# Key parts of the projection in token order, turned by DMA transposes, instead of PE turns

**Profile.** How to read it: one execution, slowest core, us unless ns; L and a number is a source line. 1 busy time by engine, 2 the same in 40 slices (tenths; PEclk the granted TensorE clock), 3 DMA queues, 4 the chain that set the end, 5 groups by cost and what they waited for, 6 DMA issues and landing times.

```text
span 295.6 us, 6420 instructions; the slowest of 8 cores (293.8 to 295.6 us)
## 1 busy us (share of the span) xinstructions
PE 266.6 (90%) x2581; PEld 204.7 (69%) x2581; DVE 258.6 (87%) x425; ACT 211.6 (72%) x203; POOL 210.6 (71%) x167
## 2 busy tenths in 40 slices
PE   6789889999999997987788888888888899999996
PEld 6677878888888885644455555555555798888885
DVE  4599999999989889999899999999999997786631
ACT  3653454344454359899989999999999897866631
POOL 8569835777767679889978888888888994342221
PEclk9999999999999999999899999999999999999999
DMA  5999863444457644697849694544400009996000
GB/s 140 283 356 293 142 139 82 106 110 106 109 124 127 124 109 93 68 155 130 196 128 219 164 213 87 83 85 87 83 4 2 0 22 260 333 354 238 1 1 18
DMA packets 22476, 39.73 MB, mean 134 GB/s; under 512 B 4205, under 2 KB 16958, under 8 KB 21822
## 3 DMA queue, kind: packets, MB, share of 16 engines
q1 hardware_dynamic: 14336, 32.02, 45.2%
q10 hardware_dynamic: 8110, 7.29, 10.2%
HBM read 29.17 MB, written 8.32 MB: 127 GB/s over the span
## 4 chain that ended last, share of the span: by engine, by line
DVE 46%; PE 40%; ACT 5%; POOL 3%; DMA 2%; issue 2%; SPq 1%; DVEq 0%; ACTq 0%
DVE s L1175 30%; PE pacc L1029 5%; PE pt L790 4%; ACT e L643 4%; PE pk L86 3%; PE pgu L86 3%; PE pgu L88 3%; PE pk L87 2%; PE pgu L87 2%; DMA vT<-in_ctx 2%; PE pk L88 2%; PE pv L86 2%; PE pv L87 2%; PE pv L88 2%; DVE kint L1099 2%; DVE ctx_lo L1056 2%
## 5 line engine op out<-in xcount | busy, mean ns | idle before, releaser
L1175 DVE TENSOR_SCALAR_CACHE_REDUCE s<-ps 128x1024 f32<-128x1024 f32 (+2 forms) x112 | 117.0, 1107 | 2.1 <-PE ps L868 1.9
L522 POOL TENSOR_SCALAR pT<-words 128x2048 bf16<-128x2048 uint8 (+1 forms) x56 | 87.3, 1577 | 8.9 <-ACT words L650 5.8
L643 ACT ACTIVATE e<-s,bias,sq 128x6404 uint8<-128x6404 f32 x15 | 86.0, 5731 | 1.1
L868 PE MATMUL ps<-kT,qT 128*128 128x512 bf16 (+2 forms) x208 | 62.8, 378 | 11.4 <-DVE s L1175 7.6
L565 ACT ACTIVATE vT<-pv,bv 128x512 f32<-128x512 f32 (+1 forms) x25 | 15.6, 674 | 42.8 <-PE pv L88 42.8
L464 POOL TENSOR_TENSOR kr<-kq 128x1024 f32<-128x1024 f32 (+1 forms) x13 | 24.3, 1870 | 26.2 <-DVE kq L1104 26.1
L86 PE MATMUL pk<-wkv_hi,ctx_hi 128*128 128x256 f32 x94 | 30.4, 323 | 5.9 <-DVE kint L1099 4.2
L868 PEld LDWEIGHTS ps<-kT,qT 128*128 128x128 bf16 x208 | 14.0, 98 | 28.7 <-DVE s L1175 25.1
L913 PEld LDWEIGHTS po<-v,pT 128*128 128x128 bf16 (+1 forms) x832 | 26.4, 96 | 9.3 <-POOL pT L522 6.1
L549 POOL TENSOR_TENSOR act_in<-gu,share 128x256 f32<-128x256 f32 (+1 forms) x17 | 11.6, 680 | 25.6 <-PE pat L1019 20.7
L896 PEld LDWEIGHTS pw<-ident,e 128*128 128x128 f32 x184 | 23.3, 144 | 9.2 <-issue 1.6
(11 more groups left out here) (203 smaller groups left out, 633.2 us busy)
## 6 DMA issues: line engine op xcount, KB each, us to landing
w<-in_experts SPq DMA_DIRECT2D x16, 768.0 KB, 11.2
kT<-kT_parts SPq DMA_DIRECT2D x13, 600.4 KB, 6.6
vT<-in_ctx SPq DMA_DIRECT2D x11, 512.0 KB, 11.5
kT_parts<-turned ACTq DMA_DIRECT2D x11, 384.0 KB, 6.8
kT_parts<-turned ACTq DMA_DIRECT2D x11, 240.0 KB, 4.9
kT<-turned SPq DMA_DIRECT2D x36, 48.0 KB, 4.3
wkv<-in_Wkv SPq DMA_DIRECT2D x2, 256.0 KB, 6.0
vT<-in_ctx SPq DMA_DIRECT2D x2, 256.0 KB, 5.5
```

The lines of the kernel that those rows point to most:

```text
L522: nc.gpsimd.tensor_scalar(*unpacking(u % 2, g), 1.0, 0.0, ALU.mult, ALU.add).then_inc(unpacked, 1)
L643: nc.scalar.activation(e8[:, u % 2, :], s[:, u % 2, :], ACT.Exp, bias=bias[:, u % 2:u % 2 + 1], scale=sq[:, u:u + 1], accum_out=sums[:, u: ...
L868: mm = nc.tensor.matmul(ps[:, piece_buffer(u, c), b - a:b - a + m], qT[:, u, :], kT[:, u % NEAR, b:b + m], start=True, stop=True)
L1175: nc.vector.tensor_scalar(s[:, j, a:a + w], ps[:, piece_buffer(u, c), 0:w], 1.0, None, ALU.mult, ALU.max, accum_out=smax[:, j, c:c + 1]).t ...
```

**Old kernel.**

| | before |
|---|---|
| median of 3 runs | 298.61 us (297.84 to 310.72) |
| the profiled execution | 297.37 us, span of its slowest core 295.6 us (cores 293.8 to 295.6) |
| busy over the span | PE 266.6 us, VectorE (DVE) 258.6, ScalarE (ACT) 211.6, GpSimd (POOL) 210.6 |
| busy in 53.00:61.00 | PE 8.00 of 8.00, DVE 7.79, ACT 3.55, POOL 5.92 |
| busy in 93.00:101.00 | PE 8.00 of 8.00, DVE 7.16, ACT 3.12, POOL 5.55 |
| chain that ended last, by line | DVE s<-ps 30%, PE pt (the turns of the keys) 4%, ACT e 4% |

**Task.**

```python
# layernorm(x) attends to ctx (6404 tokens, D = 256, 16 heads of 16), int8/uint8 fake quantisation
q = (layernorm(x) @ Wq + bq) / sqrt(16)         # per head: (tokens, 16)
k, v = split(ctx @ Wkv + bkv)
q, k = fq_sym(q, axis=-1), fq_sym(k, axis=-1)   # scale max|.|/127 for each token and head
v = fq_sym(v, axis=tokens)                      # scale for each channel
p = fq_unsigned(softmax(q @ k.T), axis=-1)
x = x + tanh(g_xattn) * ((p @ v) @ Wp + bp)
# then a mixture of 64 experts (top 8) and a shared expert on layernorm(x)
x = x + tanh(g_ffn) * moe(layernorm(x))
```

**Modification.**

`turned`, `pt` and the PE turns of keys go. The buffer `kn` holds the parts with tokens in partitions, a row of 64 bf16 for each head: high, middle and low part and 16 zeros, so that two heads fill 128 columns. ScalarE writes the high and the middle part as bf16 casts, GpSimd the rest `kr1` (now one buffer) and the low part. SP issues DMA transposes of [128 tokens, 384 columns] from `kn` into the three slots of `kT` (heads 0 to 5), four to a chunk; the other five pairs of heads are stored to HBM in token order and loaded by one DMA transpose for a pair. `qT` holds a head's three copies of q in the upper or the lower 64 rows, with zeros elsewhere. `pk` becomes two buffers, half of VectorE's part of `ctx_lo` goes to GpSimd from chunk 4 on, the context is loaded six chunks ahead instead of all at once, and the special scores of the last chunk for head 0 go.

```diff
 NEAR = 3
-STORES = 2
+AHEADC = 6
+PAIRS = H // 2
+NKR = -(-NK // 16) * 16
+LASTR = NKR - (NC - 1) * KC - 2 * P
+KROW = 4 * HD
 PARTS = 3
 BKROWS = 32 * (PARTS - 1) + 1
-QR = PARTS * HD
...
-            ([("turned", [P, 2, PARTS, KD, KC], BF16), ("h", [P, D], F32), ("hT", [P, KD, P], F32),
-              ("wkv_hi", [P, KD, 2 * D], F32R), ("bk3", [P, D], BF16), ("wq", [P, KD, D], F32), ("bq", [P, D], F32), ("qf", [P, D], F32), ("qint", [P, D], BF16),
+            ([("kn", [P, 2, 4, H * KROW], BF16), ("h", [P, D], F32), ("hT", [P, KD, P], F32),
+              ("wkv_hi", [P, KD, 2 * D], F32R), ("bk3", [P, D], BF16),
...
         banks = [
-            [("pk", [P, 4, D], F32), ("pv", [P, KD, KC], F32), ("pt", [P, PARTS, KD, KC], BF16), ("pq", [P, KC], F32)],
+            [("pk", [P, 2, 4, D], F32), ("pv", [P, KD, KC], F32), ("px", [P, KC], F32), ("pq", [P, KC], F32)],
             [("ps", [P, 2, SC], F32), ("pw", [P, 3, KC], F32), ("po", [P, KC], F32)],
...
-        kT_d = nc.dram_tensor("kT_parts", (KD, P, PARTS, NK), BF16, kind="Internal").ap()
-        qT_d = nc.dram_tensor("qT_rows", (KD, P, PARTS, P), BF16, kind="Internal").ap()
+        kn_d = nc.dram_tensor("k_rows", (NKR, (PAIRS - NEAR) * P), BF16, kind="Internal").ap()
+        qT_d = nc.dram_tensor("qT_rows", (KD, P, P), BF16, kind="Internal").ap()
...
+        def heads(ap):
+            return ap.rearrange("p i (h e) -> p (i h) e", e=HD)
+
+        def part_of(c, part):
+
+            return kn[:, c % 2, 0:tiles(c), :].rearrange("p i (h r) -> p (i h) r", r=KROW)[:, :, part * HD:(part + 1) * HD]
+
+        def near_count(c):
+
+            return 16 * (4 * (c // 2) + tiles(c))
+
+        def store_count(c):
+
+            return 16 * (c // 2 + 1 + (1 if c == NC - 1 else 0))
+
+        def lo1_count(c):
+
+            return c + 1 + max(0, c - CTXS)
...
 
         def store(queue, c):
 
-            w = width(c)
-            queue.wait_ge(turned_taken, c + 1)
-            for g, rows in ((0, slice(NEAR * HD, P)), (1, slice(0, P))):
-                queue.dma_start(kT_d[g, rows, :, c * KC:c * KC + w], turned[rows, c % 2, :, g, 0:w]).then_inc(stored[c % 2], 16)
+            queue.wait_ge(parts_ready, c + 1)
+            full = 4 if c < NC - 1 else 2
+            at = c * KC + full * P
+            queue.dma_start(kn_d[c * KC:at, :].rearrange("(i p) d -> p i d", p=P),
+                            kn[:, c % 2, 0:full, NEAR * P:PAIRS * P]).then_inc(stored[c % 2], 16)
+            if c == NC - 1:
+                queue.dma_start(kn_d[at:NKR, :], kn[0:LASTR, c % 2, full, NEAR * P:PAIRS * P]).then_inc(stored[c % 2], 16)
...
             def near(c):
                 if c == 0:
-                    sp.wait_ge(made, 3)
                     sp.wait_ge(made_dve, 1)
-                    sp.wait_ge(made_act, 1)
-                sp.wait_ge(turned_taken, c + 1)
-                w = width(c)
-                for u in range(0 if c < NC - 1 else 1, NEAR):
-                    sp.dma_start(kT[0:QR, u, c * KC:c * KC + w],
-                                 turned[u * HD:(u + 1) * HD, c % 2, :, 0, 0:w]).then_inc(near_in[c % 2], 16)
-
-            def load_head(u):
-                sp.wait_ge(scored, NSC * (u - NEAR + 1))
-                g, r = divmod(u * HD, P)
-                sp.dma_start(kT[0:QR, u % NEAR, :],
-                             kT_d[g, r:r + HD, :, :].rearrange("d t n -> (d t) n")).then_inc(heads_in[u % NEAR], 16)
+                sp.wait_ge(parts_ready, c + 1)
+                for i in range(tiles(c)):
+                    rows = P if c < NC - 1 or i < 2 else LASTR
+                    at = c * KC + i * P
+                    sp.dma_start_transpose(kT[:, :, at:at + rows], kn[0:rows, c % 2, i, 0:NEAR * P]).then_inc(near_in[c % 2], 16)
+
+            def load_pair(n):
+                sp.wait_ge(scored, NSC * 2 * (n - NEAR + 1))
+                cols = slice((n - NEAR) * P, (n - NEAR + 1) * P)
+                sp.dma_start_transpose(kT[:, n % NEAR, :].rearrange("p (i n) -> p i n", i=1),
+                                       kn_d[:, cols]).then_inc(pairs_in[n % NEAR], 16)
...
-            for c in range(3, NC):
+            for c in range(3, AHEADC):
...
-                sp.dma_start(dst, src).then_inc(ffn_in, 16)
             for c in range(NC):
                 near(c)
                 if c >= NC - 2:
                     store(sp, c)
+                if c + AHEADC < NC:
+                    load(c + AHEADC)
...
-            sp.wait_ge(v_unpacked, NC)
-            for u in range(6, H):
-                if u - 6 < EARLY:
-                    load_weights(u - 6)
-                load_head(u)
+                sp.wait_ge(stored[b], store_count(NC - 1 - (NC - 1 - b) % 2))
+            for n in range(NEAR, PAIRS):
+                load_pair(n)
+                if n == NEAR:
+                    sp.wait_ge(v_unpacked, NC)
+                load_weights(n - NEAR)
...
             def split_low(c):
                 pool.wait_ge(hi_ready, c + 1)
                 at = slice(0 if c else D, width(c))
+                if c > CTXS:
+                    rest = slice(width(c) // 2, width(c))
+                    pool.tensor_tensor(ctx_lo[:, c % CTXS, 0, rest], raw(c, rest)[:, 0, :],
+                                       ctx_hi[:, c % CTXS, 0, rest].bitcast(F32), ALU.subtract).then_inc(lo1_ready, 1)
                 pool.tensor_tensor(ctx_lo[:, c % CTXS, 1, at], raw(c, at)[:, 1, :],
                                    ctx_hi[:, c % CTXS, 1, at].bitcast(F32), ALU.subtract).then_inc(lo1_ready, 1)
 
-            def split_keys(c):
...
-                b, n = c % 2, tiles(c) * D
-                if c == 0:
-                    pool.wait_ge(kq_first, 1)
-                else:
-                    pool.wait_ge(kq_ready, c)
-                pool.tensor_tensor(flat(kr1[:, b])[:, 0:n], flat(kq[:, b])[:, 0:n], split_view(kq, b)[:, 0:n],
+            def rest_of_keys(c):
+
+                pool.wait_ge(khi_ready, c + 1)
+                if c:
+                    pool.wait_ge(parts_ready, c)
+                pool.tensor_tensor(heads(kr1[:, 0:tiles(c), :]), heads(kq[:, c % 2, 0:tiles(c), :]), part_of(c, 0),
                                    ALU.subtract).then_inc(rest_ready, 1)
-                pool.wait_ge(rest_ready, c + 1)
-                pool.tensor_tensor(klo[b][:, :, :].rearrange("p i d -> p (i d)")[:, 0:n], flat(kr1[:, b])[:, 0:n], split_view(kr1, b)[:, 0:n],
+
+            def low_of_keys(c):
+
+                pool.wait_ge(kmid_ready, c + 1)
+                pool.tensor_tensor(part_of(c, 2), heads(kr1[:, 0:tiles(c), :]), part_of(c, 1),
                                    ALU.subtract).then_inc(parts_ready, 1)
...
                 if 2 <= c < NC - 2:
                     split_low(c + 2)
+                low_of_keys(c)
...
-            def take_turned(c):
-                act.wait_ge(turned_ready, c + 1)
+            def high_of_keys(c):
+                if c:
+                    act.wait_ge(kq_ready, c)
+                else:
+                    act.wait_ge(kq_first, 1)
                 if c >= 2:
-                    act.wait_ge(stored[c % 2], STORES * 16 * (c // 2))
-                    act.wait_ge(near_in[c % 2], 16 * NEAR * (c // 2))
-                w = width(c) // 2
-                nc.scalar.copy(turned[:, c % 2].bitcast(U32)[:, :, :, 0:w],
-                               pt[:, :, :, :].bitcast(U32)[:, :, :, 0:w]).then_inc(turned_taken, 1)
+                    act.wait_ge(stored[c % 2], store_count(c - 2))
+                    act.wait_ge(near_in[c % 2], near_count(c - 2))
+                nc.scalar.copy(part_of(c, 0), heads(kq[:, c % 2, 0:tiles(c), :])).then_inc(khi_ready, 1)
+
+            def middle_of_keys(c):
+                act.wait_ge(rest_ready, c + 1)
...
             split_high(2)
             act.wait_ge(k_taken, 1)
             nc.scalar.copy(kq[:, 0], kint[:, :, :]).then_inc(k_first, 1)
             act.wait_ge(bv_in, 16)
             for c in range(NC):
-                if c == 2:
-                    take_turned(1)
-                    store(act, 1)
                 take_v(c)
+                if c == NC - 1:
+                    middle_of_keys(c)
+                if c == 1:
+                    store(act, 0)
...
                     act.wait_ge(hT_turned, 1)
                     nc.scalar.copy(hT[:, :, :].rearrange("p k n -> p (k n)"), pq[:, 0:D]).then_inc(hT_ready, 1)
-                if c + CTXS < NC:
-                    split_high(c + CTXS)
                 if c == 0:
+                    high_of_keys(0)
+                    split_high(CTXS)
                     act.wait_ge(qsteps, VAR1)
                     nc.scalar.activation(ln[:, 1:2], ln[:, 0:1], ACT.Sqrt).then_inc(root, 1)
+                    middle_of_keys(0)
+                if c + 1 < NC:
+                    high_of_keys(c + 1)
+                if c and c + CTXS < NC:
+                    split_high(c + CTXS)
...
-                    take_turned(c if c > 1 else 0)
```

(107 more changed lines are left out.)

63 lines of the change are left out of this document (18 added, 45 removed).

**Effect.** The kernel now needs 5.8% more time.

The changed kernel takes 315.74 us (median of 4 runs, 313.94 to 316.41) against 298.23 us: the ratio is 1.0585, 95% interval 1.0522 to 1.0649. It is slower by 17.5 us. The chip has a second, slower state that some executions fall into, as the 310.72 us among the runs of the kernel before; all ratios here leave such executions out.

The account below looks back on a forecast made before the run. The prediction took a ring of ScalarE, GpSimd and the store to bind the key projection, 8.1 us a chunk against PE's 7.56: 298.6 + 4 - 1 + about 1 for transfers = 303 us, 80% between 292 and 317.

Parts of the forecast that it names:

- the turns were PE's 1.36 us, and without them PE needs 6.2 us a chunk: Key projection: 24 PE turns a chunk go, 1.36 us in the chain; PE alone would then need 6.2 us, before 7.56.
- the ring closes at ScalarE's store, 8.1 us: Key projection: store of chunk c waits for GpSimd's low part and precedes the next high cast; 8.1 us against 7.56.
- VectorE loses half of ctx_lo's work: Key projection: GpSimd gets half of one ctx_lo piece, about 0.67 us, and VectorE loses as much, needing 6.4 us.
- in the first 45 us VectorE binds and little changes: First 45 us of the key projection: VectorE binds, so little changes; no term in the sum.
- at the end the turn and the copy go, -1 us: End of the key projection: the last chunk's PE turn and ScalarE's copy go, -1 us.
- The allowance of 1 us for the new transfers: New transfers: about 1 us added to the sum; a store must land within a period beside four transposes.
- within the two heads: Scores: paced by VectorE's evictions and unchanged, if a pair of heads (1.6 MB) arrives within two heads.
- the unpriced transposes: New transfers: no row prices a DMA transpose, so the range was made longer upward.
- A rival, TensorE's clock: Key projection, follow-up theory: PE idles, its granted clock falls to 0.7 to 0.85, its matmuls set the pace; no chance given.

**Why the prediction was right in direction and four times too small.**

The prediction said 303 us (292 to 317), slower by 4.4 us, because a serial ring of ScalarE, GpSimd and a store would take 8.1 us a chunk where PE had needed 7.56. The kernel took 315.7 us, slower by 17.5 us. By the starts of VectorE's operations in the two traces, 6.1 us of it lie ahead of chunk 4, 6.9 us in the seven periods from chunk 4 to chunk 11, and 4.8 us behind them; the forecast had nothing ahead of chunk 4, about +4 us in the periods, -1 us at the end and +1 us for the new transfers.

- **Main cause.** The change puts ScalarE's casts between VectorE's `kq` (the quantised keys multiplied back to f32) and GpSimd's rest, so that GpSimd waits for ScalarE, and VectorE's next `kq`, which stands while GpSimd's low part runs, waits for GpSimd. The ring goes round in 8.6 us: after GpSimd's low part `kq` needs 1.09 us more, then high cast 1.05, rest 2.15, two pieces of ctx_lo 0.91 and 1.26, low part 2.14. GpSimd idles 2.24 us of it each chunk, waiting for the cast. With GpSimd reading the two parts from the f32 words, as the kernel before did, and with ctx_hi and the store moved in ScalarE's order, the kernel took 302.8 us (ratio 1.0142) with all transposes in place, and both the 6.1 and the 6.9 us were gone; with those two moves alone it took 313.5 us (1.0524). That is 10.7 us from cutting this ring; at most 5.9 us of them (12 chunks of 0.49) can be two GpSimd operations of the same ring, which read dense words in that run and took 1.89 us for 2.14. Taking GpSimd off the casts alone, without the moves, was not run.
- **The step "the turns were PE's 1.36 us, and without them PE needs 6.2 us a chunk" held in kind.** PE came off the pace: it was busy 51.4 of the 59.5 us from chunk 4 to chunk 11, at a granted clock of 0.78. But VectorE had been busy 7.2 to 7.8 of every 8 us already, and it never got the room: its busy time between chunks 4 and 11 rose from 48.9 to 54.6 us.
- **The step "the ring closes at ScalarE's store, 8.1 us" named the right ring and the wrong closing link.** The forecast let the store of a chunk release the next high cast. In the changed kernel the store is issued by 82.13 us, and the cast waits 0.7 us longer, for `kq`, which ends at 82.80. The link that closes the ring is read from the trace: `kq` stands while GpSimd's low part runs and ends 1.08 to 1.09 us after it in six chunks in a row (5 to 10). No run removed this link by itself. The period is 8.50 us, and over the seven periods between chunks 4 and 11 that is +6.9 us, where the forecast was about +4 over eight. The store's ring exists beside it: with ctx_hi ahead of the high part alone, ScalarE stood 17.1 us at the store and the kernel took 318.9 us.
- **The step "VectorE loses half of ctx_lo's work" missed outright.** Half the elements took 1.52 us where the whole took 1.12 in the mean, since the operation now falls into GpSimd's rest; undisturbed, half takes 0.42 us and the whole 0.69, so that even without GpSimd the step was worth 0.27 us and not 0.67. Operations with two inputs in SBUF were lengthened in this way (`kq`, ctx_lo), while `kint`, which has its keys in PSUM, took 1.22 us before and after. This is what the Trainium skill, "SBUF — State Buffer", section "Who interferes with whom", states: VectorE and GpSimd share one pair of SBUF ports, which is an exclusive lock, and a VectorE instruction with two SBUF inputs contends for it with a GpSimd instruction that reads SBUF. The trace agrees, with `kq` at 1.73 us for 1.23 when it starts 0.64 us ahead of the low part's end. The small `kscale`, which has one input in SBUF, was held up as well: 2.13 us in chunk 4, until 0.04 us after the low part's end, where it took 0.20 before; with its input in PSUM it took 0.22 to 0.23.
- **The step "in the first 45 us VectorE binds and little changes" missed by 6.1 us.** The forecast put nothing here, and chunk 4's `kq` came that much later. The high cast of chunk 2 has to wait until chunk 0's transposes and store have landed (2.2 us in the trace), and GpSimd's and VectorE's ctx_lo of chunk 4 stood behind it, so that `kq` of chunk 3 was 4.3 us late (1.7 of them were there at chunk 2 already, for a reason that is not shown); the 1.9 us more that `kscale` of chunk 4 stood for GpSimd's low part are about the rest. Plain DMAs in place of the transposes did not help here: the cast then stood 4.4 us for the store, and chunk 4's `kq` started at 57.1 us instead of 55.8. With GpSimd off the casts, and the two moves in ScalarE's order, this `kq` starts at 49.6 us, as in the kernel before (49.7).
- **The step "at the end the turn and the copy go, -1 us" had the wrong sign.** Behind chunk 11 the kernel lost 4.8 us. The last chunk's keys now reach the scores through three transposes: issued in 5.3 us, then landing, with VectorE idle 2.85 us at head 0's last piece. Between the first evictions of head 0 and head 1 11.8 us pass, where it was 8.1. This part is what is left in the run with GpSimd taken off the casts: there the last `kq` starts 2.0 us earlier than before the change, and the first eviction of head 2 6.2 us later.
- **The allowance of 1 us for the new transfers was too small.** With plain DMAs in place of the 51 transposes from SBUF the kernel took 313.3 us, 2.4 us less; with the two moves in ScalarE's order in place, 2.7 us; and the landing waits of chunk 2 come on top. The transposes from HBM, of 1.6 MB each, cost nothing that the trace shows: four of the five were issued from 160 us on and landed in 11.1 to 12.5 us, within the two heads, and the kernels run alike from head 2 on, as forecast. The range up to 317 us reached the measured time by luck: its upper part was there for the unpriced transposes, and they were not what cost most.
- **A rival, TensorE's clock, fell for the periods.** PE began to wait (gaps of 4.4 and 3.9 us at 27 and 39 us), and its granted clock lay at 0.67 to 0.81 of full speed in the stretches between 45 and 150 us, as means of the levels of 1.2 and 2.4 GHz, where it had been 1.00 up to 135 us. With 24 idle matmuls a chunk the clock was granted at 1.00 from 60 to 120 us, the period stayed at 8.50 us and the kernel took 319.0 us. Whether the 1.4 us between heads 1 and 2 are the clock's stays open.

**What to carry to other kernels.**

When work moves from an engine with a queue of its own to engines that already pass a buffer round, write down the whole cycle from one use of the buffer to the next, with every in-order neighbour and every shared port, not only the busy sums: here no engine's busy time grew by more than 1 us a chunk, and the cycle, at 8.5 us, was longer than each engine's share (VectorE's, the longest, was 7.8). Two rings of nearly equal length hide each other, so cutting one shows nothing or makes it worse; the idle time that comes back after each cut (2.24 us before GpSimd's rest) points at the one still closed. A helper engine that reads its input where the producer left it, rather than from another engine's cast of the same data, stays out of the ring.

**What the hardware showed that was not expected.**

- A DMA transpose of [128, 384] bf16 from SBUF takes 1.26 us to issue where a plain DMA of the same bytes took 0.63, and one of [6416, 128] from HBM takes 8.3 us; the landing of the small ones (median 3.0 us between 60 and 140 us) was no longer than that of the plain, smaller ones of before (4.2 between 45 and 105).
- VectorE's tensor_tensor with two SBUF inputs (`kq`), begun while a GpSimd operation ran, was lengthened from 1.23 to as much as 3.18 us. In the cases named above it ended 1.08 to 1.09 us after the GpSimd operation, however early it had begun, so the profile shows such a wait only as a longer operation. Half a ctx_lo took longer than the whole had.
- It holds the other way round too: with the two moves in ScalarE's order a `kq` began at 98.38 us and GpSimd's low part 0.6 us behind it; `kq` ended at 100.09, and the low part took 3.14 us where it takes 2.14.
- VectorE's tensor_scalar `kscale`, of 64 elements a partition with one SBUF input, took up to 2.13 us when it met GpSimd, and 0.20 otherwise.
- GpSimd's subtraction with bf16 rows of 32 bytes in every 128 as second input took 2.14 us for 128x1024, with every second half word of a dense tensor 1.90.
